# A Mamba-2 mixer and a mixture of experts on eight cores: eight weight casts issued in the output projection, not in the mixer's last two pairs of heads

### What does this kernel compute?

```python
x = x + mixer(layernorm(x))      # x: [4, 2048, 2048] f32
x = x + moe(layernorm(x))
# mixer: in_proj (2048 -> 8512), causal conv of 4 taps, state space scan over
# 64 heads of 64, chunks, then y = rmsnorm(y * silu(z)) @ out_proj_w.T (4096 -> 2048)
# moe: 16 experts, top 4 of sigmoid scores, inner size 768, and one shared expert
def step(acc, xs):
    gu_w, d_w, c = xs
    g, u = jnp.split(x @ gu_w.T, 2, axis=1)
    return (acc + c[:, None] * (silu(g) * u @ d_w.T), None)
routed, _ = jax.lax.scan(step, jnp.zeros_like(x), (gate_up_proj, down_proj, combine.T))
shared = silu(x @ shared_gate_w.T) * (x @ shared_up_w.T) @ shared_down_w.T
```

### What was edited?

Four casts each of the pairs 30 and 31 are no longer issued in the mixer. The first four of the last 14 now stand behind the weights of the output projection's second group, the next four behind those of the third, and the last six stay where they were, behind the fourth, gated by g = 18, 19 and 20.

```diff
--- before.py
+++ after.py
@@ -74,7 +74,7 @@
         PRECAST.append((_e, _c))
 NPP = 2
 NPRO = 16
-NPRE = NPRO + 62 * NPP
+NPRE = NPRO + 58 * NPP
 
 
 def load_w2(gpsimd, din, hand, og, quarters=(0, 1, 2, 3)):
@@ -381,7 +381,7 @@
                 if i + 1 < 32:
                     load_w(2 + half + 2 * (i + 1))
                 for part in PRECAST[NPRO + (2 * (i - 1) + half) * NPP:
-                                    NPRO + (2 * i - 1 + half) * NPP]:
+                                    NPRO + (2 * i - 1 + half) * NPP] if i < 30 else []:
                     precast(gpsimd, din, wc, hand, part)
             if i >= 2:
                 add_square(i - 2)
@@ -1032,16 +1032,18 @@
                          ).then_inc(hand["s_wr"], 16)
         gpsimd.wait_ge(hand["s_rl"], 1)
         load_w2(gpsimd, din, hand, 1)
+        for part in PRECAST[NPRE:NPRE + 4]:
+            precast(gpsimd, din, wc, hand, part)
         for og in range(2, 4):
             gpsimd.wait_ge(s_mm, 8 * (og - 1))
             load_w2(gpsimd, din, hand, og)
-        late = PRECAST[NPRE:]
-        for g in range(18, 30):
+            for part in PRECAST[NPRE + 4:NPRE + 8] if og == 2 else []:
+                precast(gpsimd, din, wc, hand, part)
+        late = PRECAST[NPRE + 8:]
+        for g in range(18, 18 + len(late) // 2):
             gpsimd.wait_ge(s_mm, g)
             for part in late[2 * (g - 18):2 * (g - 17)]:
                 precast(gpsimd, din, wc, hand, part)
-        for part in late[24:]:
-            precast(gpsimd, din, wc, hand, part)
 
     def pe(tensor):
         def transposes(tt):
```

### Where does the old version spend its time?

One profiled execution on the slowest core, in us unless ns is written; L12 is line 12 of the kernel. 1 busy time (PEld: TensorE's weight loads), 2 busy tenths in 40 slices (PEclk: granted clock), 3 DMA queues, 4 the chain that ended last, 5 costly groups with the idle time before them and its releaser, 6 DMA issues.

```text
span 2665.3 us, 35570 instructions; the slowest of 8 cores (2603.5 to 2665.3 us)
## 1 busy us (share of the span) xinstructions
PE 2130.5 (80%) x11962; PEld 1020.4 (38%) x11962; DVE 1119.2 (42%) x1992; ACT 970.9 (36%) x1611; POOL 552.1 (21%) x557
## 2 busy tenths in 40 slices
PE   2779999999999994999789674865665765797794
PEld 1334444444444442444334332332232332343342
DVE  4558888888888881223352110111111111121121
ACT  2657878777787871001102111211111111121121
POOL 0101212222121211000012121322120321232230
PEclk9889999999999996999899887887887887898897
DMA  7699999999999999978687999599999699857957
GB/s 189 162 117 127 131 131 130 131 128 132 131 129 129 131 131 196 165 114 228 211 180 162 206 191 206 118 235 187 207 196 206 117 225 188 178 126 138 196 112 150
DMA packets 109727, 431.02 MB, mean 162 GB/s; under 512 B 32288, under 2 KB 49056, under 8 KB 89696
## 3 DMA queue, kind: packets, MB, share of 16 engines
q0 software_dynamic: 91136, 363.50, 81.7%
q1 hardware_dynamic: 18416, 65.25, 7.8%
HBM read 1015.83 MB, written 155.78 MB: 440 GB/s over the span
## 4 chain that ended last, share of the span: by engine, by line
PE 51%; DMA 31%; another core or an unknown queue 6%; DVE 4%; issue 3%; ACT 2%; SPq 1%; POOL 1%; DVEq 0%; ACTq 0%; POOLq 0%
PE pq L427 17%; PE pq L1372 12%; DMA PD<-wdn,g_wrb 11%; DMA wt<-w1p 8%; DMA PG<-wc,g_wrb 7%; PE pS L1435 4%; PE pY L1435 4%; PE pS L1079 4%; PE pq L1079 4%; DMA out<-yb,idxS 2%; DMA PD<-wc 1%; DMA xf<-xin 1%; PE pT L1397 1%; DMA ynb<-yn_scr 1%
## 5 line engine op out<-in xcount | busy, mean ns | idle before, releaser
L427 PE MATMUL pq<-xln,wt 128*128 128x512 bf16 x3184 | 722.3, 380 | 11.4 <-DMA wt<-w1p 5.7
L1372 PE MATMUL pq<-PG,xTm 128*128 128x512 bf16 x2256 | 541.2, 388 | 64.7 <-DMA PG<-wgb,g_wrb 44.4
L1435 PE MATMUL pS<-PD,hTm 128*128 128x512 bf16 x660 | 215.3, 411 | 299.2 <-DMA PD<-wdn,g_wrb 292.3
L427 PEld LDWEIGHTS pq<-xln,wt 128*128 128x128 bf16 x3184 | 300.7, 98 | 359.9 <-issue 35.2
L1531 DVE COPY hTm<-pT 128x256 bf16<-128x256 bf16 x165 | 48.2, 292 | 763.4 <-PE pT L1383 762.9
L1372 PEld LDWEIGHTS pq<-PG,xTm 128*128 128x128 bf16 x2256 | 216.5, 100 | 301.5 <-issue 88.6
L816 DVE SCALAR_TENSOR_TENSOR acc<-raw,cw,acc 128x1024 f32<-128x1024 bf16 x192 | 303.3, 1580 | 21.8 <-ACT acc L639 8.1
L1515 ACT ACTIVATE yb<-pS,wsel 128x1024 f32<-128x1024 f32 x47 | 52.5, 1116 | 530.7 <-PE pS L1435 501.8
L375 POOL TENSOR_TENSOR accq<-accq,g 128x1024 f32<-128x1024 f32 x32 | 99.7, 3116 | 646.1 <-PE pq L427 494.2
L1311 POOL DMA_INDIRECT out<-yb,g_rt x47 | 75.5, 1606 | 761.4 <-DVE yb L1542 316.6
L1435 PE MATMUL pY<-PD,hTm 128*128 128x512 bf16 x660 | 212.8, 406 | 0.0
(11 more groups left out here) (220 smaller groups left out, 2473.5 us busy)
## 6 DMA issues: line engine op xcount, KB each, us to landing
wc<-wga POOLq DMA_DIRECT2D x128, 512.0 KB, 43.9
wt<-w1p POOLq DMA_DIRECT2D x66, 512.0 KB, 36.0
xf<-xin SPq DMA_DIRECT2D x16, 1024.0 KB, 5.9
wc<-wsx POOLq DMA_DIRECT2D x18, 512.0 KB, 48.9
g_xln2f<-w2t POOLq DMA_DIRECT2D x8, 1024.0 KB, 36.4
xres<-xin SPq DMA_DIRECT2D x32, 256.0 KB, 7.4
w2b<-w2t POOLq DMA_DIRECT2D x8, 1024.0 KB, 25.8
out<-x2sb SPq DMA_DIRECT2D x8, 1024.0 KB, 7.3
```

Of the source, the lines that this page charges most:

```text
L427: mm = tensor.matmul(pq[q % 2][0:m, 0:b - a], w[:, kc, 0:m], xln[:, kc, a:b], start=(kc == 0), stop=(kc == KC - 1))
L1372: mm = tensor.matmul(pgu[(3 * i + j) % 2][:, :], src[:, kc, :], PG[P][:, j, 512 * kc:512 * kc + 512], start=(kc == 0), stop=(kc == KC - 1))
L1435: mm = tensor.matmul(pd[db // 2][:, (db % 2) * 512:(db % 2) * 512 + 512], hT[i % 2][:, kc, :], PD[P][:, kc, db * 512:db * 512 + 512], star ...
```

### What were the times without the change?

| what | us |
|---|---|
| time, median of three runs | 2687.64 |
| the profiled execution | 2667.12 |
| its span, slowest core | 2665.3 |
| spans of the eight cores | 2603.5 to 2665.3 |
| PE busy | 2130.5 (80%) |
| DVE busy | 1119.2 (42%) |
| ACT busy | 970.9 (36%) |
| POOL busy | 552.1 (21%) |

### What did the forecast say?

The prediction took the kernel to wait for transfers where the change acts: the 25.9 us wait falls to 0 to 5 us, clock adds perhaps 1 to 2, sum about -24 us, giving 2663 us, range 2646 to 2682.

### Did it help?

Run time went down by 1.1%.

The changed kernel takes 2656.91 us (median of six runs) against 2686.26 us for the kernel before, also of six: a ratio of 0.9892, with a 95% interval of 0.9877 to 0.9906. That is 29 us gained, 25 to 33 by the interval.

What follows compares the result with a forecast made beforehand.

Steps and rivals of the forecast that it cites:

- The cause, that the first group's weights stood behind the casts: Start of output projection: TensorE waits 25.9 us for weights queued behind casts on full DMA engines; wait shrinks to 0-5 us.
- The price of a cast: Late mixer, 960 to 990 us: one cast writes 512 KB at 131 GB/s, 4.0 us of all engines; eight about 32 us.
- The sum: Output projection: wait of 25.9 us falls to 0-5 us, faster clock gives perhaps 1-2 us more; about -24 us.
- That the casts come back at no cost in the free stretch: Output projection, 2 x 16 us of casts: first four hide; next four delay third group's weights some 15 us, before needed.
- the end of the projection: End of output projection: bound by matmuls at full clock, so it moves by the whole 24 us.
- That each group's weights have tens of microseconds to spare: Output projection, 1128 to 1155 us: a group's weights have tens of microseconds before the group ahead's 55 us of matmuls end.
- The experts only shifted: Experts behind the projection: they run on their own waits and are only shifted; a part may be given back there.

### Why was the prediction right, and where a size was off?

**The cause, that the first group's weights stood behind the casts: right, and shown.** Before, TensorE (PE) waited 24 to 27 us on every core in the first quarter of the output projection for 1 MB of weights that took 65 us to land on core 1. They had been issued 31 us before the projection began; in the same queue ahead of them stood eight DRAM to DRAM casts, which turn blocks of the experts' weights into bf16, and the 16 DMA engines were full from 960 us on. With the eight casts out of the way that quarter lands in 8.4 us, all four of its group in 8 to 36 us (40 to 65 before, core 1), and the wait is 0 to 1.7 us. With only the last four of them moved the wait was 6.1 us in the mean of the cores, from 25.6, and the kernel gained 22 us. With all eight kept at the mixer's end but put behind these weights, the wait left the first group and showed up as 35.5 us in the second, and the kernel took 1.005 of the time before. The gain of 29 us is that wait, removed, together with the fact that the casts went to where the DMA engines had room.

**The price of a cast, forecast at 4.0 us from 512 KB at 131 GB/s: somewhat low.** Four casts made 19.5 us of wait, 4.9 each; eight, put ahead of the second group's weights, made 35.5 us of wait there, 4.4 each, and landed 5.0 us apart on core 1. The forecast of 32 us for eight against a wait of 26 still said the right thing, that the wait would all but vanish. The Trainium skill says in "DMA: Bandwidth & Descriptors", section "Queues, rings and completion order", that each DMA engine takes packets in turn from the queues that have work for it. By that rule a queue that competes with another for full engines gets only its share, and a load behind the casts waits longer than their own transfer takes; the second queue, which reads the activations back, is active here from 992 us on. The trace of the kernel before agrees: of four casts issued together at 957 us on core 1, the second landed 4.5 us behind the first, at 1001.0, and the next two, beside the read-back, at 1012.4 and 1030.4. How much of the wait is the read-back's isn't shown, as no run took it away.

**The sum, forecast at -24 us: the step that was too small.** The prediction left 0 to 5 us of the wait in place because the activations are read back through the same engines. At most 1.7 us was left, and more went than was counted. On core 1 the projection fell from 264.2 to 237.0 us, that is 27.2: 25.9 of wait and 1.3 beside it, most likely from the slower start after the gap (the first 16 matmuls behind it took 5.09 us, and 3.62 at full clock; the granted clock had been 0.64 in the gap). The wait of 1.6 us for the activations, just ahead of the projection, went too (1.6 to 4.3 us on the cores in both profiles of the kernel before, none in either of the changed one), since their read-back had also shared the engines with the casts: its four parts took 22 to 39 us to land on core 1 before and 9 to 27 after. Together 28.8 us on that core, as much as the 29 us measured. In the mean of the cores it is 23.7 and 26.7 us by the two profiles, since some cores wait anew for the second group's weights (below); how the rest of the 29 divides between the slowest core's stages, single profiles can't tell, as executions differ by that much. That the time came out only 6 us below the forecast is partly luck: what the sum left out on one side (the activations' wait, the part of the wait that it kept) was offset in part by the new wait, which it left out on the other.

**That the casts come back at no cost in the free stretch: mostly right.** At 1128 to 1155 us of core 1 the DMA share went from 0.35 to 1.00, PE stayed busy at full clock in all of it, and the delay of the third group's weights, forecast at some 15 us, stayed within their slack: they took 31 to 49 us to land on core 1, 13 to 33 before, and cost TensorE at most 2.1 us, on core 0. But the end of the projection has less room than the forecast gave it: with all eight casts behind the fourth group's weights the kernel gained some 15 us (4 to 26) and not 29, because they were still running when the normalized rows are stored (the last landed at 1245.8 us on core 1, 1211.3 in the changed kernel); VectorE waited 31.0 us for those stores on core 1, against 6.5, and the projection took 261.0 us in the mean of the cores.

**That each group's weights have tens of microseconds to spare: not so for the second.** The forecast looked at the third group's stretch only. With the first wait gone, TensorE reaches the second group sooner, while its weights aren't asked for before the norm factor is there. On 3 of 8 cores in each of two profiles (one core in both), TensorE waited 4 to 12 us for them (3.1 and 1.5 us on one further core each). The cause of this is open. Two explanations fell: casts directly behind those weights aren't needed for it (up to 9.9 us with none there), and it doesn't follow how late a core begins. The traces do show where the delay starts: ahead of those weights. The small load of the experts' router weights, issued between the first group's weights and the second's, landed 6 to 21 us behind the last of the first group on eight of the nine cores that waited 4 us or more (in these two profiles and in that of the kernel with all eight casts behind the third group's weights), and within about 1 us on 12 of the other 15. Why it came late isn't shown. The wait didn't occur on any core with the eight casts behind the fourth group, nor with four moved behind the third. The wait cost 4.7 us in the mean of the cores in the first profile (where cores 0 and 1 had none of it) and 2.4 in the second.

**The experts only shifted: right.** They took 1355.6 and 1359.1 us in the mean of the cores in two profiles before, and 1355.4 and 1364.4 after.

**What the first profile could not tell.** The changed kernel's mixer ended at 1013 to 1028 us, that of the kernel before at 1008 to 1014. This looked like a cost of the change of 10 us, in pairs of heads that it doesn't touch. A second profile of the kernel before had 1020 to 1028.

### What carries over to other kernels?

When an engine waits for a load that was issued in time, look at what stands ahead of it in its queue and at the DMA share from its issue to its landing: if the engines are full, each transfer ahead that nobody needs yet adds about its own length to the wait (here 4.4 to 4.9 us for a cast that writes 512 KB). It helps only to move such work into a stretch where the engines have room, and to check it against every deadline there: moved just behind the load it made the next load late, moved to the very end it ran into the stores. Half of the work moved brought about three quarters of the gain here, so find out how much the wait takes before moving all.

### What was not expected of the hardware?

The mixer's length differs by some 10 us between executions of the same kernel: the cores began the projection at 1008 to 1014 us in one profile and at 1020 to 1028 in another, with 5 to 9 and 11 to 19 us of waits for weights. And in the kernel with all eight casts behind the third group, core 5 waited until 1100 us for the last of four loads of weights issued at 1044 to 1047, although the DMA engines of that core had been busy to only 0.34 at 1080 to 1090. Its timeline and its stretch (DMA share last but one):

```profile
1100.39 9.96 PE L1079 MATMUL pq<-w2b,ynb 128*128 128x512 bf16 x34 [4.70 <-DMA w2b<-w2t]
```

```profile
1080.00:1090.00 10.00, 10.00 (x48) 4.57 (x47) 4.33 (x6) 0.00 (x0) 0.00 (x0) 1.00 0.34 79
```

In those 10 us the packets of GpSimd's queue took 11.9% of the time of the 16 engines, as much as two of them have, and from 1085 to 1090 us 7.8% (packets, MB, share of the 16 engines):

```profile
q0 software_dynamic: 191, 0.19, 11.9%
```

```profile
q0 software_dynamic: 57, 0.06, 7.8%
```

So the load wasn't held back as a whole. By 1085 us this queue had moved 112.40 MB since the start of the kernel, and 112.54 on core 0, where the same loads had all landed by then: only 0.14 MB was missing, and it went through a few packets at a time. The mean share of the 16 engines hides such a rest. Loads also don't always land in the order of issue: on core 4 of the changed kernel the first two casts issued behind the second group's last quarter landed at 1096.2 and 1101.0 us, and the quarter itself at 1104.4. Why the rest came so late stays open.
